# Recommendation kernel: the branch to the general path behind the output, both single tiles by token

### What does this kernel compute?

```python
feat = zeros((2048, NUM_FEATURES)); feat[rows, off + id] = 1.0   # nine ids
feat[:, -1] = price / 1000.0
logit_dense = feat @ w_dense + b_dense
logit_fm = 0.5 * sum(square(feat @ fm_v) - square(feat) @ square(fm_v), axis=1)
deep_in = concatenate([table[i] for table, i in zip(tables, ids)] + [price], axis=1)
h = relu(deep_in @ W1 + b1)      # to 256
h = relu(h @ W2 + b2)            # to 128
h = relu(h @ W3 + b3)            # to 64
out = logit_dense + logit_fm + (h @ Wo + bo)[:, 0]
```

### What does the change do?

Both single tiles (`LONE = 2`) now have the third layer by token, each with its own bank (`psLone`); their bias rows are put there ahead of the transposes of groups 6 and 7. Layers 3 and 4 of group 7 in the other form go, with ScalarE's relu of them. The machine sums of groups 7 and 8 are one batch, whose first parts stand before the relu of group 8. The branch to the general path follows the normal output; the general path has buffers of its own and stores its result over the first. GpSimd waits for the store, where SyncE did.

```diff
-MACHINE_AFTER = {2: (0, 1), 3: (2, 3), 4: (4,), 5: (5,), 6: (6,), 7: (7,), 8: (8,)}
+MACHINE_AFTER = {2: (0, 1), 3: (2, 3), 4: (4,), 5: (5,)}
...
-            sp.wait_ge(y_ready, 2)
+            sp.wait_ge(y_ready, LONE + 1)
             sp.dma_start(out.rearrange("(p t) -> p t", t=TILES), y[:, :]).then_inc(out_done, 16)
-            sp.wait_ge(out_done, 16)
...
+                pool.wait_ge(gy_ready, 2)
+                pool.wait_ge(out_done, 16)
+                pool.dma_start(out.rearrange("(p t) -> p t", t=TILES), gy[:, :]).then_inc(gout_done, 16)
+                pool.wait_ge(gout_done, 16)
+            pool.wait_ge(out_done, 16)
...
             h1_relu(c, 0)
-            h3_relu(b)
             h2_relu(c)
...
+            a, b, c = LAST_PAIR, LAST_PAIR + 1, LAST_PAIR + 2
+            m = machine_sums((a,))
+            h1b(a)
+            m = machine_squares((a,), m)
+            m = machine_fm((a,), m)
+            h1b(b)
+            m = machine_sums((b, c))
+            m = machine_squares((b, c), m)
+            h1b(c)
+            m = machine_fm((b, c), m)
             dve.wait_ge(dve_done, m)
 
+            dve.wait_ge(deep_done, GROUPS - LONE)
+            nc.vector.tensor_tensor(y[:, 0:EARLY_TILES], psY[:, 0:EARLY_TILES], sums[:, 0:EARLY_TILES], ALU.add)\
+              .then_inc(y_ready, 1)
+
+            def lone(i):
+
+                dve.wait_ge(lone_done, i + 1)
+                m = mark(nc.vector.scalar_tensor_tensor(out=lone_sums[:, i, 1:], in0=psLone[i],
+                                                        scalar=0.0, in1=worow, op0=ALU.max, op1=ALU.mult))
+                dve.wait_ge(dve_done, m)
+                at = EARLY_TILES + i
+                nc.vector.reduce_sum(y[:, at:at + 1], lone_sums[:, i, :], AX).then_inc(y_ready, 1)
+
+            lone(0)
+            lone(1)
 
             with dve.If(outside_found > 0):
...
-            early = TILES - SIZES[-1]
-            dve.wait_ge(last_done, 1)
-            m = mark(nc.vector.scalar_tensor_tensor(out=sums[:, TILES:], in0=psLast, scalar=0.0, in1=worow,
-                                                    op0=ALU.max, op1=ALU.mult))
-            dve.wait_ge(deep_done, GROUPS - 1)
-            nc.vector.tensor_tensor(y[:, 0:early], psY[:, 0:early], fm[:, 0:early], ALU.add).then_inc(y_ready, 1)
-            dve.wait_ge(dve_done, m)
-            nc.vector.reduce_sum(y[:, early:], sums[:, early:], AX).then_inc(y_ready, 1)
...
+            def lone_bias(i):
                 pe.wait_ge(ones_ready, 1)
-                hot_tiles(IDS_LAST[0])
-                nc.tensor.matmul(psLast, ones[0:1, :], b3row, start=True, stop=False)
-                pe.wait_ge(h2_ready, GROUPS)
-                nc.tensor.matmul(psLast, h2[:, tokens(GROUPS - 1)], w3s[:, :], start=False, stop=True)\
-                    .then_inc(last_done, 1)
+                if i == 0:
+                    hot_tiles(IDS_LAST[0])
+                else:
+                    pe.wait_ge(brand_ready, 2 * GROUPS)
+                    pe.wait_ge(small_ready, 2 * GROUPS)
+                nc.tensor.matmul(psLone[i], ones[0:1, :], b3row, start=True, stop=False)
+
+            def layer3_by_token(i):
+                pe.wait_ge(h2_ready, GROUPS - LONE + i + 1)
+                nc.tensor.matmul(psLone[i], h2[:, tokens(GROUPS - LONE + i)], w3s[:, :],
+                                 start=False, stop=True).then_inc(lone_done, 1)
...
             a, b, c = LAST_PAIR, LAST_PAIR + 1, LAST_PAIR + 2
             keep_busy(psId, FILL_ROWS)
+            lone_bias(0)
             transposes(a)
             layer3(a - 1)
             layer1(a)
             layer4(a - 1)
+            lone_bias(1)
             transposes(b)
...
             layer1(c)
             layer4(a)
-            layer3(b)
             layer2(c)
-            layer4(b)
-            last_tile()
+            layer3_by_token(0)
+            layer3_by_token(1)
```

More of the change, by code:

```diff
@@ L58 @@
 PAIR = 2
-SIZES = [PAIR] * (TILES // PAIR - 1) + [1] * PAIR
+LONE = 2
+SIZES = [PAIR] * (TILES // PAIR - 1) + [1] * LONE
 STARTS = [sum(SIZES[:g]) for g in range(len(SIZES))]
@@ L105 @@
 FILL_SPREADS = 2
-LAST_PAIR = GROUPS - 3
+LAST_PAIR = GROUPS - LONE - 1
+EARLY_TILES = TILES - LONE
+LONE_COLS = 1 + H3
 FILL_FROM = 4
@@ L209, in rec_kernel @@
         sq = sb("sq", [P, TILES])
-        sums = sb("sums", [P, TILES + H3])
-        fm = sums[:, 0:TILES]
+        sums = sb("sums", [P, EARLY_TILES + LONE * LONE_COLS])
+        lone_sums = sums[:, EARLY_TILES:].rearrange("p (t c) -> p t c", t=LONE)
         y = sb("y", [P, TILES])
+        gfm = sb("gfm", [P, TILES])
+        gdeep = sb("gdeep", [P, LONE])
+        gy = sb("gy", [P, TILES])
         gkept = sb("gkept", [P, TILES, NFEAT])
@@ L230, in rec_kernel @@
         psY = psH3[:, P:P + TILES]
-        psLast = psId[:, 0:H3]
+        psLone = (psId[:, 0:H3], psF[(GROUPS - 1) % 2][:, 0:H3])
         psFlag = psF[FLAG_GROUP % 2][0:1, 511:512]
@@ L295, in rec_kernel @@
         gdve_done = sem("gdve_done")
-        last_done = sem("last_done")
+        lone_done = sem("lone_done")
         y_ready = sem("y_ready")
+        gy_ready = sem("gy_ready")
         out_done = sem("out_done")
+        gout_done = sem("gout_done")
         block = ctx.enter_context(nc.Block())
@@ L597, in h1b, with tiles_of, machine_sums @@
                                         0.0, ALU.add, ALU.max).then_inc(h1b_ready, 1)
-            def machine(groups):
-                ts = slice(STARTS[groups[0]], STARTS[groups[-1]] + SIZES[groups[-1]])
+            def tiles_of(groups):
+                return slice(STARTS[groups[0]], STARTS[groups[-1]] + SIZES[groups[-1]])
+            def machine_sums(groups):
+                ts = tiles_of(groups)
                 n = ts.stop - ts.start
@@ L610, in machine, with machine_squares @@
                 dve.wait_ge(dve_done, m)
-                m = mark(nc.vector.reduce_sum(terms[:, ts, TERM_SUM, :],
-                                              terms[:, ts, 0:TERM_SUM, :].rearrange("p t s c -> p t c s"), AX))
+                return mark(nc.vector.reduce_sum(terms[:, ts, TERM_SUM, :],
+                                                 terms[:, ts, 0:TERM_SUM, :].rearrange("p t s c -> p t c s"), AX))
+            def machine_squares(groups, m):
+                ts = tiles_of(groups)
                 dve.wait_ge(dve_done, m)
@@ L617, in machine, with machine_fm @@
                 mark(nc.vector.reduce_sum(rq[:, ts], squares[:, ts, 0:2].rearrange("p t f c -> p t (f c)"), AX))
-                m = mark(nc.vector.reduce_sum(sq[:, ts], squares[:, ts, 2], AX))
+                return mark(nc.vector.reduce_sum(sq[:, ts], squares[:, ts, 2], AX))
+            def machine_fm(groups, m):
+                ts = tiles_of(groups)
                 dve.wait_ge(dve_done, m)
@@ L621, in machine @@
                 dve.wait_ge(dve_done, m)
-                return mark(nc.vector.scalar_tensor_tensor(out=fm[:, ts], in0=sq[:, ts], scalar=0.5,
+                fm = sums[:, ts] if ts.stop <= EARLY_TILES else lone_sums[:, :, 0]
+                return mark(nc.vector.scalar_tensor_tensor(out=fm, in0=sq[:, ts], scalar=0.5,
                                                            in1=terms[:, ts, TERM_SUM, E], op0=ALU.mult, op1=ALU.add))
+            def machine(groups):
+                m = machine_sums(groups)
+                m = machine_squares(groups, m)
+                return machine_fm(groups, m)
             slot_numbers()
@@ L642, in _ @@
             price_terms()
[L643 to L647, removed]
+            for g in range(1, LAST_PAIR):
+                h1b(g)
+                brand_block(g + 2)
                 if g == LAST_PAIR - 1:
@@ L701, in _ @@
                     chain(nc.vector.tensor_tensor(gs[:, :], gs[:, :], gq[:, :], ALU.subtract))
-                    chain(nc.vector.scalar_tensor_tensor(out=fm[:, bass.ds(t, 1)], in0=gs[:, :], scalar=0.5,
+                    chain(nc.vector.scalar_tensor_tensor(out=gfm[:, bass.ds(t, 1)], in0=gs[:, :], scalar=0.5,
                                                          in1=gsum[:, 0, E:E + 1], op0=ALU.mult, op1=ALU.add))
                     assert at[0] - before == steps
-            early = TILES - SIZES[-1]
-            dve.wait_ge(last_done, 1)
-            m = mark(nc.vector.scalar_tensor_tensor(out=sums[:, TILES:], in0=psLast, scalar=0.0, in1=worow,
-                                                    op0=ALU.max, op1=ALU.mult))
-            dve.wait_ge(deep_done, GROUPS - 1)
-            nc.vector.tensor_tensor(y[:, 0:early], psY[:, 0:early], fm[:, 0:early], ALU.add).then_inc(y_ready, 1)
-            dve.wait_ge(dve_done, m)
-            nc.vector.reduce_sum(y[:, early:], sums[:, early:], AX).then_inc(y_ready, 1)
+                before_last = step[0] + TILES * steps
+                step[0] = before_last
+                link(nc.vector.reduce_sum(gdeep[:, :], lone_sums[:, :, 1:], AX))
```

(13 more changed lines are left out.)

### What does the profiler show before the change?

How to read it: one execution, slowest core, us unless ns; L and a number is a source line. 1 busy time by engine, 2 the same in 40 slices (tenths; PEclk the granted TensorE clock), 3 DMA queues, 4 the chain that set the end, 5 groups by cost and what they waited for, 6 DMA issues and landing times.

```text
span 51.9 us, 1235 instructions
## 1 busy us (share of the span) xinstructions
PE 46.1 (89%) x434; PEld 33.5 (65%) x434; DVE 35.2 (68%) x130; ACT 24.2 (47%) x69; POOL 31.5 (61%) x39
## 2 busy tenths in 40 slices
PE   0999969999999999999999999999998698789900
PEld 0333426786868667797898797796793377478700
DVE  2025998999665399998079889879367719886630
ACT  0383308881668609625526617426434552566200
POOL 5157777777777777777777777777777773000000
PEclk9999999999999999999999999999999999999999
DMA  0599811332222321322232222322132223100000
GB/s 0 67 220 338 196 11 10 15 15 14 28 12 16 12 15 9 24 11 14 25 16 13 13 13 14 19 13 26 13 13 13 16 14 12 10 0 0 0 6 6
DMA packets 2182, 1.66 MB, mean 32 GB/s; under 512 B 1024, under 2 KB 1920, under 8 KB 2176
## 3 DMA queue, kind: packets, MB, share of 16 engines
q0 software_dynamic: 1024, 0.54, 19.7%
q1 hardware_dynamic: 720, 0.49, 4.5%
q10 hardware_dynamic: 432, 0.55, 2.9%
HBM read 1.58 MB, written 0.01 MB: 31 GB/s over the span
## 4 chain that ended last, share of the span: by engine, by line
POOL 54%; issue 19%; DMA 9%; PE 7%; POOLq 4%; DVE 2%
POOL Z L325 54%; DMA Z<-item_rec,ridx 6%; POOLq L125 3%; DMA rid_sb<-row_ids 3%; PE psH L789 1%; PE psH L779 1%; POOLq L331 1%; PE psH L791 1%; PE psH L810 1%; PE psId L818 1%; PE psH L802 1%; PE psId L816 1%; PE psX L767 1%; DVE sums L708 0%; DVE ridx L449 0%
## 5 line engine op out<-in xcount | busy, mean ns | idle before, releaser
L325 POOL DMA_INDIRECT Z<-user_rec,ridx x16 | 15.3, 957 | 6.3 <-issue 4.6
L325 POOL DMA_INDIRECT Z<-item_rec,ridx x16 | 15.3, 959 | 4.9 <-issue 4.9
L779 PE MATMUL psH<-XT,w_sb 101*128 101x256 f32 (+1 forms) x36 | 9.1, 375 | 0.3 <-ACT XT L365 0.2
L824 PE MATMUL psX<-still 128*128 128x512 bf16 x24 | 7.1, 457 | 1.2 <-DVE still L445 1.2
L374 ACT ACTIVATE h<-psH,facts_sb 128x256 f32<-128x256 f32 (+1 forms) x9 | 4.0, 449 | 8.5 <-PE psH L791 8.5
L596 DVE TENSOR_SCALAR h<-psH,facts_sb 128x256 f32<-128x256 f32 (+1 forms) x8 | 3.6, 448 | 5.5 <-PE psH L779 5.4
L779 PEld LDWEIGHTS psH<-XT,w_sb 101*128 101x128 f32 x36 | 5.9, 189 | 1.9 <-issue 1.4
L748 PE MATMUL psF<-part,hot 125*128 125x100 bf16 x96 | 7.0, 207 | 0.0
L748 PEld LDWEIGHTS psF<-part,hot 125*128 125x128 bf16 x96 | 5.6, 101 | 0.9
L824 PEld LDWEIGHTS psX<-still 128*128 128x128 bf16 x24 | 2.5, 113 | 4.9 <-issue 2.1
L789 PE MATMUL psH<-h,w_sb 128*128 128x256 f32 (+1 forms) x18 | 5.6, 394 | 0.0
(11 more groups left out here) (95 smaller groups left out, 70.5 us busy)
## 6 DMA issues: line engine op xcount, KB each, us to landing
w_sb<-weights ACTq DMA_DIRECT2D x1, 352.0 KB, 4.6
emap<-spread SPq DMA_DIRECT2D x1, 256.0 KB, 4.2
Z<-user_rec,ridx POOLq DMA_INDIRECT x16, 3.2
Z<-item_rec,ridx POOLq DMA_INDIRECT x16, 2.9
tab<-tables ACTq DMA_DIRECT2D x1, 153.0 KB, 3.4
slot_sb<-slots SPq DMA_DIRECT2D x1, 128.5 KB, 3.2
ids<-ints SPq DMA_DIRECT2D x1, 72.0 KB, 4.3
facts_sb<-facts ACTq DMA_DIRECT2D x1, 35.0 KB, 1.9
```

The costliest lines, as they stand in the source:

```text
L325: pool.indirect_dma_start(out=Z[:, t, at:at + REC], out_offset=None, in_=table, in_offset=bass.IndirectOffsetOnAxis(ap=ridx[:, f, t:t + 1] ...
L779: nc.tensor.matmul(psH1[c][:, 0:SIZES[g] * P], w1s[:, c * P:(c + 1) * P], XT[:, tokens(g)], start=True, stop=True).then_inc(h1_done, 1)
L824: nc.tensor.matmul(bank[:, :], still[:, 0:P], still[:, :], start=True, stop=True)
```

### How fast was the old version?

| what | us |
|---|---|
| median of 3 runs | 54.12 (53.90 to 54.42) |
| profiled execution, its own time | 54.02 |
| its span in the profile | 51.9 |
| TensorE busy | 46.1 (89%) |
| VectorE busy | 35.2 (68%) |
| GpSimd busy | 31.5 (61%) |
| ScalarE busy | 24.2 (47%) |

### What happened to the run time?

Slower: a run takes 6.5% more time than it did.

| what | before, us | after, us |
|---|---|---|
| median of 4 runs each | 54.12 | 57.72 (57.32 to 57.80) |
| profiled execution, its own time | 54.02 | 57.80 |
| its span | 51.9 | 55.9 |
| output's store issued at | 50.10 | 49.88 |
| store counted as landed behind its issue | 1.4 | 2.6 |

The ratio of after to before is 1.0647, 95% interval 1.0574 to 1.0720: slower by about 3.5 us, far outside the forecast range. Some executions come out over 1.5% above the fastest of the same kernel: the ratios leave them out, the medians include them. In the profile the store is issued sooner than before, so all the loss lies behind it: from its issue to the end of the span it is 6.0 us instead of 1.8.

The account below looks back on a forecast made before the run. Gathers set the pace up to the last single tile, so only the 6.2 us behind it could move: 0.11 + 0.05 + 0.26 - 0.02 = 0.40 us from 54.12 gives 53.7 us, range 53.3 to 54.1.

Parts of the forecast that it names:

- strongest way to the other side: Behind the last sum: the skipped branch costs 2 us instead of 1.8, giving 54.5 us; slower by over 1% got 0.07.
- the 1.1 us in which SyncE waits for the store: At the kernel's end: VectorE's jump over the general path moves under this wait, 0.26 us less.
- the other single tile's third layer: On TensorE ahead of the last second-layer pass: 0.43 us of work moves behind it, so the pass gains 0.11 us.
- the jump left VectorE's way: Between the last matmul and VectorE's start: moving the jump under the store wait saves 0.26 us.
- a late relu: On VectorE: the joint machine batch's squares' sums end at 47.18, 0.02 us late for the relu, a loss of 0.02 us.
- the second term: Between ScalarE's last relu and the last matmul: fourth layer and bias row no longer stand there, perhaps 0.05 us gained.
- the 0.30 us gap: After the last matmul, ahead of VectorE's start: read as the jump over the general path, 0.30 us.

### Why the forecast of 53.7 us was wrong

**The main cause: GpSimd was made the engine that waits for the output's store, and its closing DRAIN, which had run hidden under its gathers, then stood bare for 2.68 us in front of the final barrier.** With that one wait moved in the kernel before, the time went from 54.18 to 57.09 us. With it moved back in the changed kernel, the ratio to before fell from 1.0647 to 1.0079, 3.1 us. The DRAIN took 2,678 ns in all three kernels in which GpSimd waited late, also where it waited for VectorE's sum and not for a store. This is the step of the forecast that failed: its sum had no term for the move of the wait from SyncE to GpSimd, which put it at nothing, and it gave no reason. Its strongest way to the other side, a jump that costs more than the store hides, doesn't name GpSimd either, and had 2 us for everything behind the last sum; from the store's issue, just behind that sum, to the end it was 6.0 us (49.88 to 55.9). Its rows showed what SyncE's wait cost and not what GpSimd does after a wait. The closing instructions of the trace before held the warning: GpSimd's DRAIN started at 29.0 and ended at 46.8 us, 3.5 us behind the end of its last gather's instruction (43.3), while SyncE's took 7 ns.

**The second cause: the jump doesn't hide under the store, it delays it.** The forecast took the 1.1 us in which SyncE waits for the store as room for VectorE's jump over the general path, and the store as fixed; this step failed too. With SyncE waiting, the ratio was 1.0079 with the branch behind the output and 0.9847 with it ahead of the output: 1.26 us, of which the traces show 0.8 between the start of the last tile's layer one and the end. They also show how. In the traces of all eight kernels, the one before included, a fetch of 8 KB of instructions follows VectorE's jump 1.1 to 1.7 us later and moves with it: from the jump at 46.6 us and the fetch at 48.34, where the branch stood earliest, to 49.7 and 51.13 in the changed kernel and 51.1 and 52.22, just past the span, where it waited for the store. Right behind the output that is just when the store's packets go: in the changed kernel 135 of 144 went before the fetch, the last 9 at 51.43 us, when it was through, and the store landed 2.6 us behind its issue instead of 1.4. With the jump held back until the store had landed, the packets went in one burst and landed after 1.5 us. The Trainium skill, Runtime: NRT & Kernel Launch, Instruction fetch mechanics, says that a taken branch whose target is outside the fetched window forces a DMA fetch of the target's page before execution can go on. The traces agree that a fetch follows the jump. They don't show VectorE waiting for it: in the kernel before, the branch is at 49.0 us and the next product at 49.59, while the fetch runs from 50.17 to 50.5. So the target was there already, or the engine doesn't wait; no run tells which.

The last packet went 51.16 - 50.10 = 1.06 us behind the store's issue before, and 51.50 - 49.88 = 1.62 us after. These 0.56 us are more than the fetch's own 0.31 us: from 51.00 to 51.12 us the trace shows no packet at all, and the nine hadn't gone either. From the last packet to the landing it was about 0.4 us before and about 1.0 us after. The Trainium skill, DMA: Bandwidth & Descriptors, Queues, rings and completion order, says that a semaphore increment lands only after every earlier write of the same DMA engine, across its queues. That would put the store's count behind the fetch's write; no run here tells that part apart, and it stays open.

**What was right: the tail itself.** The forecast gained 0.11 us where the other single tile's third layer no longer stands ahead of the last second layer, 0.05 us where the fourth layer and the bias row left the way of the last matmul, 0.26 us where the jump left VectorE's way, and gave 0.02 us back for a late relu. With the whole change kept, but SyncE waiting for the store and VectorE's branch held back until the store had landed, the last layer one starts at 46.44 us just as before, so the terms can be read: the last second layer starts at 47.45 instead of 47.53 and its second half 0.10 us sooner; ScalarE's last relu starts 0.11 us sooner (48.17 instead of 48.28), and the last matmul starts at 48.59 instead of 48.84, which leaves 0.25 - 0.11 = 0.14 us for the second term, three times its estimate; VectorE starts 0.04 us behind TensorE's end, 0.28 us less than before; VectorE's relu starts at the same 47.16, as the squares' sums ahead of it end at 47.08 and not at 47.18, so nothing was lost there. The store is issued at 49.57 instead of 50.10: 0.53 us, where 0.40 were forecast. In the changed kernel the stretch from the last layer one's start to the store's issue is 0.54 us shorter. So the direction and most terms of the tail were right, and its sum came out 0.13 us low, mostly by the second term.

That the jump was the 0.30 us gap between TensorE's last matmul and VectorE's product was also right, at least for most of it: in the kernel before with only the branch moved to an earlier idle stretch it shrank by 0.21 us. But it had to be moved forward for that, not behind the output. With the whole change kept except for two things, the branch ahead of the output and SyncE waiting, the kernel took 53.33 us, ratio 0.9847.

In sum, by the ratios: the tail with the branch ahead of the output 0.9847, or -0.8 us; branch behind the output +1.3 us; GpSimd's wait +3.1 us; together 1.0647. By the traces, from the last layer one's start to the end of the span (5.5 us before, 9.1 us after), the same steps are -0.5, +0.8 and +3.4 us. Each trace is one execution, and the ratios have several. The kernel before with the earlier branch also came out 0.6 us faster where its trace showed 0.2. What the moved branch gains besides is not settled.

### What carries over to other kernels?

Choose the engine that waits for the last store by what it does after the wait: SyncE was through in 0.2 us, GpSimd needed 2.68 us for its DRAIN, and that only stayed hidden where GpSimd reached its end early. Whether its indirect gathers are the reason was not tried. A branch over a rarely taken path was cheapest here in an idle stretch before the end: just ahead of the last step its jump is bare, and beside the last store the fetch behind it holds up the store's packets. When a change touches who ends last, read the closing instructions of every queue, not only the chain up to the output.

### What did the runs show of the hardware that was not expected?

- GpSimd's DRAIN took exactly 2,678 ns each of three times that it came 7.5 to 10 us behind the last gather's issue, whatever the wait ahead of it. Why it takes that with nothing left to gather was not tried.
- In each of the three traces in which the branch stood right behind the output, the last 9 of the store's 144 packets went only when a fetch of 8 KB of instructions was through (0.31 us in the changed kernel), and the 8 KB store landed 2.3 to 2.6 us behind its issue instead of 1.4 to 1.5.
- A jump over the general path took VectorE about 0.6 us (branch at 51.1, DRAIN at 51.7) where nothing else could hide it, and a fetch of 8 KB of instructions followed the jump after 1.1 to 1.7 us in the traces of all eight kernels.
- In the two traces in which GpSimd drained late and the branch stood behind the output, the barrier took 0.6 us from the end of GpSimd's DRAIN (55.3 to 55.9, and 53.1 to 53.6), against 0.3 us in the kernel before with GpSimd's wait (54.4 to 54.7). This is not explained.
